# Node lists ordered inside the first neighbour convolution, and two scatters issued among the next batch's gathers

### What is the reference?

```
h = relu(layernorm(x)); x = x + L0(adj, h)      # top 25 neighbours, rows gathered, max, linear
h = relu(layernorm(x)); x = x + L1(h, adj)      # attention
h = relu(layernorm(x)); x = x + L2(h, adj)      # attention
h = relu(layernorm(x)); x = x + L3(h, adj, adj) # two graph convolutions, elu after each
# L0:
vals, idx = top_k(where(A != 0, -arange(N), -inf), 25)
agg = where(valid, X[idx], -inf).max(axis=2)
agg = where(degree <= 25, maximum(agg, 0), agg)
out = relu(concat([X, agg]) @ W + b)
# L3, one convolution (called twice):
out = x @ w_root + b + ((mask.T @ x) / deg) @ w_rel
```

### What was edited?

On VectorE the one-hots are written before the first split instead of behind it, the reduction of tile 5 moves behind the split, and the indices (`list_nodes`) are written between the reductions of tiles 6 and 7 instead of behind `divide`. On TensorE the lists are ordered behind the first 16 of the 48 neighbour matmuls of the first convolution instead of behind all 48. On GpSimd the scatters of tiles 6 and 7 no longer follow the gathers of their own batch: they come after the first four gathers of the next batch's tile 0 (the last batch has them at its end).

```diff
+DEFER = 4
@@ gather_tile (GpSimd)
                 for s in range(slots):
+                    if t == 0 and s == DEFER:
+                        scatter_best(g - 1, 1 - q, 6)
+                        scatter_best(g - 1, 1 - q, 7)
                     row = FIRST[t] + s
@@ gather (GpSimd)
-                for t in range(4, T):
+                for t in range(4, 6):
                     scatter_best(g, q, t)
...
             gather(B - 1, 1)
+            scatter_best(B - 1, 1, 6)
+            scatter_best(B - 1, 1, 7)
@@ iteration (VectorE)
+                if left >= 2:
+                    mark(placed_at)
+                split(g, 0)
                 if left >= 1:
                     reduce(g + 1, 5)
-                split(g, 0)
-                if left >= 2:
-                    mark(placed_at)
                 if left >= 2:
                     reduce(g + 1, 6)
+                    list_nodes(g + 2, q)
                     reduce(g + 1, 7)
                 if left >= 3:
                     select(g + 3, o, (0,), range(0, 7))
                 divide(g, 0)
-                if left >= 2:
-                    list_nodes(g + 2, q)
@@ conv (TensorE)
                         neighbours(0, k, TILES[s])
                         neighbours(1, k, TILES[s])
+                    if k == 0 and lists is not None:
+                        pe.wait_ge(ideg_sb, g + 1)
+                        sort_lists(*lists)
                 pe.wait_ge(part_sb, 12 * g + 6 * n + 6)
                 for h in range(2):
                     neighbours(h, 2, range(T)).then_inc(neigh_ps, 1)
-                if lists is not None:
-                    pe.wait_ge(ideg_sb, g + 1)
-                    sort_lists(*lists)
```

### What did one profiled run look like?

The page is one execution under the profiler, slowest core; times in us unless marked ns, Lnnn a source line. Parts: engine busy times, 40 slices in busy tenths (PEclk is TensorE's granted clock), DMA queues, the critical chain, the costliest instruction groups (busy, mean ns, idle before and its releaser), DMA issues.

```text
span 1633.5 us, 20643 instructions
## 1 busy us (share of the span) xinstructions
PE 1022.1 (63%) x6130; PEld 671.1 (41%) x6146; DVE 1242.1 (76%) x3552; ACT 681.4 (42%) x1119; POOL 1077.7 (66%) x1057
## 2 busy tenths in 40 slices
PE   0020057378847778477947777577936875778777
PEld 0020043264426444363527444453426442744473
DVE  6988676997879867997879867997979555754472
ACT  1030034354525355444625454445534562644453
POOL 3777777776777677776777677776777677750000
PEclk9975579589978889689978888688978898889889
DMA  5364342325413262315413262316322341212000
GB/s 176 112 192 113 81 149 60 88 48 169 152 48 86 81 216 74 90 47 170 149 49 86 82 229 60 89 46 215 106 52 60 90 143 46 50 47 84 0 1 13
DMA packets 95588, 157.27 MB, mean 96 GB/s; under 512 B 20342, under 2 KB 62332, under 8 KB 95372
## 3 DMA queue, kind: packets, MB, share of 16 engines
q1 hardware_dynamic: 62060, 88.62, 16.3%
q0 software_dynamic: 33312, 66.45, 15.8%
HBM read 142.41 MB, written 12.58 MB: 95 GB/s over the span
## 4 chain that ended last, share of the span: by engine, by line
POOL 35%; DVE 24%; issue 18%; PE 16%; ACT 3%; DMA 2%; POOLq 1%; DVEq 0%; ACTq 0%; SPq 0%
POOL gath L424 31%; PE psA L1236 6%; POOL gath L419 4%; DVE score L941 4%; DVE stats L744 2%; DVE best L910 2%; PE psA L1306 2%; DVE tmp L921 2%; DVE found L844 2%; DVE top L842 2%; PE psC L1385 1%; DMA gath<-h_rows,order 1%; ACT hn L588 1%; PE psD L1232 1%; DVE hcT L921 1%
## 5 line engine op out<-in xcount | busy, mean ns | idle before, releaser
L424 POOL DMA_INDIRECT gath<-h_rows,order x913 | 942.8, 1033 | 306.5 <-issue 276.1
L910 DVE TENSOR_REDUCE best<-gath 128x128 f32<-128x3200 f32 (+7 forms) x64 | 207.7, 3254 | 119.8 <-DMA gath<-h_rows,order 118.0
L1201 PE MATMUL psB<-ident,hn 128*128 128x128 f32 x192 | 53.2, 434 | 279.1 <-ACT hn L588 256.3
L549 ACT ACTIVATE prob<-score,negmax 128x1024 f32<-128x1024 f32 x128 | 147.1, 1149 | 129.4 <-DVE negmax L941 76.1
L588 ACT ACTIVATE hn<-xs,shift,root 128x128 f32<-128x128 f32 x168 | 67.0, 481 | 266.7 <-DVE shift L757 266.7
L1236 PE MATMUL psA<-mask,score 128*128 128x512 bf16 x752 | 165.0, 379 | 1.0 <-issue 0.2
L1201 PEld LDWEIGHTS psB<-ident,hn 128*128 128x128 f32 x192 | 34.3, 217 | 293.2 <-ACT hn L588 268.9
L1353 PE MATMUL psB<-prob,gz 128*128 128x512 f32 x256 | 131.6, 644 | 21.3 <-ACT gz L559 21.3
L1306 PE MATMUL psA<-gn,probT 128*128 128x128 f32 x1024 | 134.8, 290 | 0.0
L1306 PEld LDWEIGHTS psA<-gn,probT 128*128 128x128 f32 x1024 | 129.3, 206 | 0.8
L1236 PEld LDWEIGHTS psA<-mask,score 128*128 128x128 bf16 x768 | 75.5, 98 | 98.3 <-issue 10.3
(11 more groups left out here) (179 smaller groups left out, 2239.5 us busy)
## 6 DMA issues: line engine op xcount, KB each, us to landing
raw<-in_adj_dram SPq DMA_DIRECT2D x64, 512.0 KB
kraw<-in_adj_dram SPq DMA_DIRECT2D x64, 512.0 KB, 5.9
gath<-h_rows,order POOLq DMA_INDIRECT x977, 2.5
h<-in_x_dram SPq DMA_DIRECT2D x8, 512.0 KB
h_rows<-h SPq DMA_DIRECT2D x8, 512.0 KB, 3.6
xs<-in_x_dram SPq DMA_DIRECT2D x8, 512.0 KB, 4.6
hn<-agg_rows SPq DMA_DIRECT2D x8, 512.0 KB, 7.2
out_dram<-xs SPq DMA_DIRECT2D x8, 512.0 KB, 3.5
```

What stands on the lines that cost most here:

```text
L424: return nc.gpsimd.indirect_dma_start(out=dst[0:parts], out_offset=None, in_=h0_rows[q][:, :], in_offset=bass.IndirectOffsetOnAxis(ap=orde ...
L549: nc.scalar.activation(prob[:, t % 2, :], score[:, t % 2, :], ACT.Exp, bias=negmax[:, t:t + 1], scale=-1.0, accum_out=total[:, t:t + 1]).t ...
L910: V.tensor_reduce(out=best[:, t, :], in_=rows.rearrange("p (s c) -> p c s", c=C), axis=AX_X, op=ALU.max).then_inc(reduced, 1)
L1201: last = nc.tensor.transpose(dst[:, t * P:(t + 1) * P], src[:, t * P:(t + 1) * P], ident[:, :])
```

### How long did it take before?

| | |
|---|---|
| median of 3 runs | 1633.52 us (1629.48 to 1638.21) |
| the profiled execution: time, span | 1635.49 us, 1633.5 us |
| busy: VectorE (DVE), GpSimd (POOL) | 1242.1 us (76%), 1077.7 us (66%) |
| busy: TensorE (PE), ScalarE (ACT) | 1022.1 us (63%), 681.4 us (42%) |
| chain that ended last: POOL, DVE, issue, PE | 35%, 24%, 18%, 16% |
| POOL gathers (L424) | 913, busy 942.8 us, idle just before them 306.5 us |

### Did it help?

Faster: a run takes 1.7% less time than it did.

The kernel after takes 1607.37 us (1607.22 to 1610.53, 4 runs) against 1634.52 us before (1629.48 to 1638.21, 4 runs): a ratio of 0.9834, 95% interval 0.9805 to 0.9863. The profiled span went from 1633.5 to 1605.5 us.

What follows compares the result with a forecast made beforehand. A loop through lists, gathers, attentions, convolution and ordering was taken to bound the kernel. 6.8 us less 2.6 gave about 4.2 for each of six lists, 25 us; less some microseconds for meeting transfers, 1611 us (1603 to 1622).

Steps and rivals of the forecast that it cites:

- The loop that bounds the kernel: Steady iterations: lists, GpSimd's gathers of tiles 0 to 2, attentions, last normalisation, first convolution, then ordering matmuls behind the neighbour matmuls.
- The size of the gain: Per list, 6.8 us from 32 neighbour matmuls leaving the loop, less 2.6 us for two scatters: about 4.2 us.
- gathers meeting other transfers: GpSimd's gathers now meet other transfers; some microseconds were taken off the gain for this.
- GpSimd able to use the whole gain: Before the first gather, GpSimd has 4.47 us of waiting to give up and loses two scatters and their small waits.
- The one-hots having to come sooner: On VectorE, the earlier ordering needs the one-hots sooner; they cost 3.25 us, with 1.67 us idle before the split.
- the split would come no later: On VectorE, idle time and the reduction of tile 5 moved away make room for the one-hots before the split.
- The way to a slower kernel: Ordering does not come forward; two scatters lengthen six or seven loops by 2.6 us, to about 1651 us.
- VectorE's slack: VectorE's 10.28 us idle at tile 2 covers the convolution ending about a microsecond later.

### Why was the prediction right?

The prediction was 1611 us, with 1603 to 1622 as its range; the kernel takes 1607.37 us against 1634.52 before.

The main cause is that the next batch's lists are ready 6.92 us sooner in each of six loops: from the last normalisation to the written indices it takes 14.51 us instead of 21.43, as 32 of the 48 neighbour matmuls no longer stand ahead of them. At the first of the six turns from one batch's gathers to the next's, the neighbour matmuls ahead of the lists took 10.31 us of the chain that ended last, and now take 3.40. With that part of the change alone the kernel took 1615.18 us, against 1636.57 us before on the same chip; with only the two scatters moved among the next batch's gathers it took 1649.55 us, slower than before.

- **The loop that bounds the kernel**, from the lists over the gathers of tiles 0 to 2 and the attentions to the next lists, was named rightly. From the reduction of tile 2 to the last normalisation it is 68.02 us before and 68.08 after; what the change saved elsewhere in the loop shortened it from 181.81 to 177.68 us.
- **The size of the gain** was right: I took 6.8 us for the 32 matmuls less 2.6 for the two scatters, 4.2 us a loop, and the loops became 4.13 us shorter. The gathers of tiles 0 to 2 with the scatters among them took 94.17 us instead of 91.46, which is 2.71 more. I had also taken off some microseconds for gathers meeting other transfers; they were not lost, since of those 2.71 us the two scatters explain about 2.6. A further 3.2 us of the 28.0 between the profiled spans lie ahead of and behind the loops, where I had priced nothing and no run tells their cause; the prediction owes nothing to them, for the loops alone give 24.8 us of the 25 forecast.
- **GpSimd able to use the whole gain** held, but with nothing to spare at two of the six turns. There its program jumps back to the head of its loop between the last scatter and the next gather: after the change, at the second turn the scatter ends at 546.01 us, the indices at 547.95, and the jump is over at about the same time; at the fourth turn the jump ends a trace later than the indices (the first gather comes 1.04 us behind them, where 0.85 to 0.91 is usual). By these rows, lists that are ready still sooner would bring next to nothing at these two turns; no run tried it. With the scatters left ahead of the gathers, GpSimd waited for the reductions of tiles 6 and 7 and started 4.69 us behind the lists on average instead of 0.93. So the deferral costs 2.8 us a loop and saves 3.8 once the lists are early: worth some 5 us of the gain in the traces, and a loss of 13 us where the lists are late. The times agree: of two kernels timed together, the one without the deferral took 1615.18 us (1614.17 to 1617.14) and the one with it, its one-hots back in their old place, 1610.72 (1609.40 to 1613.37). The prediction charged the deferral with its cost and did not price what it saves.
- **The one-hots having to come sooner** (VectorE's marks, with which TensorE orders the lists) was wrong, though it cost the forecast nothing. Written behind the split again, they still ended 0.25 to 1.01 us before the ordering matmuls began, and the kernel took 1610.72 us, not to be told from the whole change (ratios 0.9847 and 0.9834, with overlapping intervals). What sets the start of the ordering is the end of the first 16 matmuls, not the one-hots. That the split would come no later held: it starts 5.74 us behind the normalisation before and after.
- **The way to a slower kernel**, lists that do not come forward while the scatters lengthen the loop, to 1651 us, is real: two of the runs show it. With the scatters alone it was 1649.55 us; with the indices written behind the division again, although the lists were ordered early, 1653.98 us. In the kernel after VectorE reached the indices in time, with only two reductions between the split and them: it stood idle for 0.61 to 1.78 us for the ordering matmuls at the six turns.
- **VectorE's slack** covers the later convolution, as assumed: on average over the six turns the division ends 21.74 us behind the normalisation instead of 20.40, which is the microsecond or so that I had expected. VectorE's wait for tile 2, which was between 7.7 and 13.3 us at the six turns, is now between 3.3 and 8.3, so GpSimd still comes last there.

One reading of the gather rows matters for this sum. A gather's row is 0.94 us long, but in the kernel before the reduction of tile 2 starts at 470.79 us, 2.0 us behind the end of its last gather's row at 468.74, the 68th of the batch:

```profile
467.83 0.91 POOL L424 DMA_INDIRECT gath<-h_rows,order  x1 [0.30 <-issue]
```

The Trainium skill says why in "Perfetto Trace Analysis", section "DMA Instruction — SWDGE (GPSIMD)": the end that the profiler shows is that of generating the descriptors, not of moving the data. The trace agrees: the median from issue to landing is 2.5 us. So 68 gathers cost the loop their issue, 68 times, and their landing once.

### What carries over to other kernels?

Where an engine only issues transfers from a list, look for the last thing that stands ahead of the list, on every engine that has a part in making it: here the ordering on TensorE and the index write on VectorE both stood there. With the ordering moved up and the index write left behind all of the gain was lost (1653.98 us against 1636.57 before); the other half alone was not run. Work that is pushed past the point where a wait ends is not free if it lands in the same loop; it is paid for there (2.7 us for two scatters here), and is worth it only if the engine would otherwise be late for what it waits for. Before moving something "so that it is ready in time", read from the rows whether it is already.

### What did the runs show of the hardware that was not expected?

A jump back to the head of GpSimd's loop cost 2.34 and 2.38 us between a scatter and the next gather, where 0.30 us is usual. The kernel after hides nearly all of it in the wait for the lists; with the scatters ahead of the gathers it lay open at two of six turns. The Trainium skill, in "Runtime: NRT & Kernel Launch", section "Instruction fetch mechanics", says that a taken branch whose target is outside the instructions held at that time stalls until they are fetched. The gap at the loop's line would fit that, but no run here shows the fetch itself: with the scatters ahead of the gathers the trace has two packets of an instruction queue (q14) at each of the two jumps, in 550 to 556 and in 905 to 916 us, and does not tell whose instructions they were.
